# Second attention of a fused block: transposed residual sum built by products, and three query products ahead of the first scores

**Profiler page.** How to read it: one execution, slowest core, us unless ns; L and a number is a source line. 1 busy time by engine, 2 the same in 40 slices (tenths; PEclk the granted TensorE clock), 3 DMA queues, 4 the chain that set the end, 5 groups by cost and what they waited for, 6 DMA issues and landing times.

```text
span 70.2 us, 1317 instructions; the slowest of 8 cores (69.4 to 70.2 us)
## 1 busy us (share of the span) xinstructions
PE 61.3 (87%) x436; PEld 36.5 (52%) x436; DVE 47.6 (68%) x121; ACT 39.1 (56%) x144; POOL 27.0 (38%) x41
## 2 busy tenths in 40 slices
PE   5999997799978899997998999997998998988530
PEld 1334657466644477433752797784555544345300
DVE  0084989697999689969499835568898944092340
ACT  0710339999996869843493211999999411031200
POOL 6421022998989994040000300058858600003000
PEclk9999999999999999999999999999999999999999
DMA  0999999997998100000000000000000000000003
GB/s 5 281 96 161 231 390 410 384 175 106 252 284 321 72 8 0 0 0 0 9 0 0 0 0 0 0 0 0 9 0 0 0 0 0 0 0 0 0 31 118
DMA packets 2247, 5.87 MB, mean 84 GB/s; under 512 B 385, under 2 KB 833, under 8 KB 1986
## 3 DMA queue, kind: packets, MB, share of 16 engines
q1 hardware_dynamic: 1952, 5.65, 30.1%
q10 hardware_dynamic: 290, 0.15, 0.7%
HBM read 5.54 MB, written 0.26 MB: 83 GB/s over the span
## 4 chain that ended last, share of the span: by engine, by line
PE 52%; DVE 26%; ACT 8%; issue 5%; POOL 3%; DVEq 1%; ACTq 0%; POOLq 0%
PE SC L215 9%; PE SC L191 9%; PE PT L234 6%; PE SC L338 6%; DVE probt L693 4%; DVE nmax L682 4%; PE O L279 3%; PE O L322 3%; ACT prob L491 3%; PE A L279 2%; DVE bn L617 2%; POOL rs L878 2%; PE PT L471 2%; PE SC L394 2%; PE A L322 2%
## 5 line engine op out<-in xcount | busy, mean ns | idle before, releaser
L493 ACT ACTIVATE prob<-SC,nmax 128x128 f32<-128x128 f32 x32 | 11.3, 458 | 2.8 <-DVE nmax L682 2.8
L682 DVE TENSOR_REDUCE nmax<-SC 128x4 f32<-128x512 f32 x16 | 10.7, 683 | 3.2 <-PE SC L215 3.1
L878 POOL TENSOR_TENSOR rs<-ve,halfm 128x1 f32<-128x1 f32 x4 | 2.5, 622 | 20.5 <-DVE ve L621 20.5
L491 ACT ACTIVATE prob<-SC,nmax 128x128 f32<-128x128 f32 x32 | 9.2, 468 | 2.0 <-DVE nmax L682 2.0
L883 POOL TENSOR_TENSOR prob<-prob,prec 128x512 f32<-128x512 f32 x7 | 7.2, 1040 | 7.9 <-DVE prec L687 7.9
L234 PE MATMUL PT<-w,prob 128*128 128x128 f32 x56 | 9.1, 285 | 0.9 <-POOL prob L883 0.4
L693 DVE COPY probt<-PT 128x512 f32<-128x512 f32 x14 | 9.5, 679 | 0.4 <-PE PT L234 0.3
L493 ACT ACTIVATION_READ_ACCUMULATOR prob<-SC,nmax 128x1 f32 x32 | 9.3, 299 | 0.0
L234 PEld LDWEIGHTS PT<-w,prob 128*128 128x128 f32 x56 | 5.9, 140 | 4.9 <-ACT prob L491 1.7
L191 PE MATMUL SC<-warm_src 128*128 128x512 bf16 x19 | 7.2, 539 | 0.9 <-POOL warm_src L920 0.9
L215 PE MATMUL SC<-k,q 64*128 64x256 f32 x32 | 4.3, 399 | 0.5 <-ACT prob L491 0.5
(11 more groups left out here) (170 smaller groups left out, 113.8 us busy)
## 6 DMA issues: line engine op xcount, KB each, us to landing
wf<-in_wf SPq DMA_DIRECT2D x2, 512.0 KB, 9.2
wq<-in_wq SPq DMA_DIRECT2D x1, 1024.0 KB, 11.3
wo<-in_wo SPq DMA_DIRECT2D x1, 1024.0 KB, 15.6
wkv<-in_wkv SPq DMA_DIRECT2D x1, 512.0 KB, 10.9
wlow<-in_wlow SPq DMA_DIRECT2D x1, 272.0 KB, 15.5
x<-in_x SPq DMA_DIRECT2D x1, 256.0 KB, 2.9
ctxn<-in_ctxn SPq DMA_DIRECT2D x1, 256.0 KB, 9.2
ctxt<-in_ctxt SPq DMA_DIRECT2D x1, 256.0 KB, 11.0
```

The costliest lines, as they stand in the source:

```text
L491: last = act.activation(out, src, ACT.Exp, bias=nmax[:, n, h:h + 1])
L493: last = act.activation(out, src, ACT.Exp, bias=nmax[:, n, h:h + 1], accum_out=psum_[:, n - BANKS, h:h + 1])
L682: dve.tensor_reduce(nmax[:, n, :], SC[n % S_BANKS][:, :].rearrange("p (h j) -> p h j", h=BH), AX_X, ALU.max, negate=True).then_inc(S["nmax ...
L878: pool.tensor_tensor(rs[:, n:n + 1], ve[:, n:n + 1], halfm[:, :], ALU.pow).then_inc(S["rs"], 1)
```

**Starting point.**

| | before |
|---|---|
| median of 3 runs | 72.06 us |
| profiled execution, its own time | 72.0 us |
| its span, slowest core (core 3) | 70.2 us |
| spans of the eight cores | 69.4 to 70.2 us |
| mean granted TensorE clock | 0.992 to 1.000 |
| busy PE, VectorE, ScalarE, GpSimd | 61.3, 47.6, 39.1, 27.0 us |
| DMA | 5.87 MB, busy mostly before 24 us |

**Task.**

```python
x = x + tanh(g_xattn[0]) * L0_xattn(layernorm(x), ctx)          # 8 heads, four windows of 128 columns
x = x + tanh(g_ffn[0])   * L0_ffn(layernorm(x))                 # fp8-quantised linear layer
#   q = clip(z / scale, -448, 448) rounded to fp8; out = q * output_scale
x = x + tanh(g_xattn[1]) * L1_xattn(layernorm(x), ctx)          # 32 query heads, 8 key heads of 16
#   xn = x * rsqrt(mean(x * x) + eps) * ln_w
#   q, k, v = xn @ wq.T, ctx @ wk.T, ctx @ wv.T
#   attn = softmax(q @ k.T / 4); out = (attn @ v) @ wo.T
x = x + tanh(g_ffn[1])   * L1_ffn(layernorm(x))                 # low rank, 8 gated experts
```

**Patch.** The transposed `x2` is no longer made from `x2`. TensorE multiplies `x1` by the identity into the same PSUM regions while VectorE still works on the fp8 layer, and later adds the clipped fp8 output times `gid`, the identity scaled by gate times output scale. `zu` and `zq` become float32, and the clip runs in two halves. `x2` itself is still computed on VectorE, for the statistics and the last residual. Of the dummy products, five become two and nine are dropped. The last of the four chunks of the column mean of `wq1` moves behind the fp8 layer's product, and its copy `wmean` moves on ScalarE behind the load of the exponential's table. The products of the third query come ahead of the first scores, with the mean terms and `rsb` between them; a third PSUM bank holds them.

```diff
-        zu = sb("zu", [P, DM], BF16); zq = sb("zq", [P, DM], BF16)
+        zu = sb("zu", [P, DM]); zq = sb("zq", [P, DM]); gid = sb("gid", [P, P])
-        WQ1_MEAN, WLOW_MEAN, RSB = SC[3], PT[1], PT[0]
+        WQ1_MEAN, WLOW_MEAN, RSB = SC[3], PT[1], SC[3]
-        Y, YQT, Z, XHT, XLT, UP = [SC[1], SC[0]], [SC[1], PT[1]], ...
-        QP1, O1 = [A, O], [A, O]
+        Y, YQT, Z, XHT, XLT, UP = [SC[1], SC[0]], [PT[0], PT[1]], ...
+        QP1, O1 = [A, O, PT[0], A], [A, O]
...
 # TensorE
             pe.wait_ge(S["zeroed"], 6)
+            for c in range(NCH - 1):
+                wq1_mean_mm(c)
+            pe.wait_ge(S["x1"], 1)
             for c in range(NCH):
-                pe.wait_ge(S["wq1"], c + 1)
-                last = mm(WQ1_MEAN[:, :], share[:, :], wq1[:, c, :], start=c == 0, stop=c == NCH - 1)
-            last.then_inc(S["wq1_mean"], 1)
-            warm(5, A)
+                mm(XHT[c // 2][:, c % 2 * P:(c % 2 + 1) * P], x1[:, c * P:(c + 1) * P], ident, start=c % 2 == 0, stop=False)
+            warm(2, A)
...
+            wq1_mean_mm(NCH - 1)
             pe.wait_ge(LD["wlow"], 16)
...
-            warm(9, O)
+            pe.wait_ge(S["gid"], 1)
             for c in range(NCH):
-                pe.wait_ge(S["x2"], c // 2 + 1)
-                last = pe.transpose(XHT[c // 2][:, c % 2 * P:(c % 2 + 1) * P], x2[:, c * P:(c + 1) * P], ident)
+                pe.wait_ge(S["zq"], c // 2 + 1)
+                last = mm(XHT[c // 2][:, c % 2 * P:(c % 2 + 1) * P], zq[:, c * P:(c + 1) * P], gid[:, :], start=False,
+                          stop=c % 2 == 1)
...
-            q1_mm(0)
-            q1_mm(1)
+            for rep in range(2):
+                for c in range(NCH):
+                    q1_mm(rep, c)
+            q1_mm(2, 0)
+            q1_mm(2, 1)
+            q1_mean(0)
+            pe.wait_ge(S["rs"], 3)
+            mm(RSB[:, 0:P], rs[:, 2:3].to_broadcast([P, P]), ident, start=True, stop=True).then_inc(S["rsb_mm"], 1)
+            q1_mm(2, 2)
+            q1_mm(2, 3)
+            q1_mean(1)
             score_pair(BANKS)
-            q1_mm(2)
+            q1_mean(2)
             score_pair(BANKS + 2)
-            q1_mm(3)
+            for c in range(NCH):
+                q1_mm(3, c)
+            q1_mean(3)
...
 # ScalarE
+            act.wait_ge(S["fac"], 2)
+            act.activation(gid[:, :], ident, ACT.Copy, scale=fac[:, F_GOUT:F_GOUT + 1]).then_inc(S["gid"], 1)
...
-            act.wait_ge(S["wq1_mean"], 1)
-            act.activation(wmean[:, :], WQ1_MEAN[:, :], ACT.Copy).then_inc(S["wmean"], 1)
             act.wait_ge(S["fac"], 5)
...
             act.activation(spare[:, :], halfm[:, :], ACT.Exp)
+            act.wait_ge(S["wq1_mean"], 1)
+            act.activation(wmean[:, :], WQ1_MEAN[:, :], ACT.Copy).then_inc(S["wmean"], 1)
...
 # VectorE
-            dve.wait_ge(S["zu"], 2)
-            clip(zq[:, :], zu[:, :]).then_inc(S["zq"], 1)
-            dve.wait_ge(S["zq"], 1)
-            for at in halves:
+                dve.wait_ge(S["zu"], h + 1)
+                clip(zq[:, at], zu[:, at]).then_inc(S["zq"], 1)
+            for h, at in enumerate(halves):
+                dve.wait_ge(S["zq"], h + 1)
```

More of the change, by code:

```diff
@@ L130, in flamingo_block @@
         O0, O0T, ON0T = [O[:, 0:P], A[:, 0:P]], [O[:, P:2 * P], A[:, P:2 * P]], PT[0]
-        WQ1_MEAN, WLOW_MEAN, RSB = SC[3], PT[1], PT[0]
+        WQ1_MEAN, WLOW_MEAN, RSB = SC[3], PT[1], SC[3]
         WO, LOWP, LS = SC[0], PT[0], SC[1]
-        Y, YQT, Z, XHT, XLT, UP = [SC[1], SC[0]], [SC[1], PT[1]], [A, SC[2]], [SC[1], SC[0]], [A, O], [SC[2], PT[1]]
-        QP1, O1 = [A, O], [A, O]
+        Y, YQT, Z, XHT, XLT, UP = [SC[1], SC[0]], [PT[0], PT[1]], [A, SC[2]], [SC[1], SC[0]], [A, O], [SC[2], PT[1]]
+        QP1, O1 = [A, O, PT[0], A], [A, O]
         LD = {n: sem("ld_" + n) for n in ("x", "mask1", "cst", "w0", "ctxn", "maskb", "wf8", "wf8_late", "wo0", "ctxt", "wkv1",
                                           "wq1", "wo1", "wlow", "wup")}
-        S = {n: sem(n) for n in """warm_set zeroed wq1_mean wmean mud wlow_mean wlow_c rsb_mm rsb mrow bn mv ve rs gain inv fac lim bqs identb erow
+        S = {n: sem(n) for n in """warm_set zeroed gid wq1_mean wmean mud wlow_mean wlow_c rsb_mm rsb mrow bn mv ve rs gain inv fac lim bqs identb erow
              xln0 k0_mm q0_mm k0 q0 v0_mm v0 kv1_mm v1 k1b ws wa wm wt wt_dve wu wu_dve wq8 wq1
@@ L208, in score_pair @@
                         pe.wait_ge(S["k1b"], 1)
+                    if b == 2:
+                        pe.wait_ge(S["rsb"], 1)
                     queries, keys = q1[:, b // 2, :], k1b[:, :, :]
@@ L229, in transposes @@
                 if n == BANKS:
-                    pe.wait_ge(S["rsb"], 1)
+                    pe.wait_ge(S["q1"], 3)
                 if n == BANKS + 1:
@@ L274, in values @@
                         pe.wait_ge(S["o1"], pair - 1)
-                    if b == 0 or b == 2:
-                        pe.wait_ge(S["q1"], 3 + pair)
+                    if b == 0:
+                        pe.wait_ge(S["q1"], REP)
                 for h in range(BH):
@@ L314, in queries0_mm, with wq1_mean_mm, q1_mm, q1_mean @@
                 mm(Q0P[n][:, at], w0[:, WQ0:WQ0 + P], xln0[:, at], start=True, stop=True).then_inc(S["q0_mm"], 1)
[L316 to L320, removed]
-                    pe.wait_ge(S["xht"], c // 2 + 1)
[L322 to L331, removed]
+            def wq1_mean_mm(c):
+                pe.wait_ge(S["wq1"], c + 1)
+                last = mm(WQ1_MEAN[:, :], share[:, :], wq1[:, c, :], start=c == 0, stop=c == NCH - 1)
+                if c == NCH - 1:
+                    last.then_inc(S["wq1_mean"], 1)
+            def q1_mm(rep, c):
+                if rep == 3 and c == 0:
+                    pe.wait_ge(S["q1"], 1)
+                if rep == 0:
+                    pe.wait_ge(S["xht"], c // 2 + 1)
+                mm(QP1[rep][:, 0:P], wq1[:, c, rep * P:(rep + 1) * P], xht[:, c, :], start=c == 0, stop=False)
+            def q1_mean(rep):
+                if rep == 0:
+                    pe.wait_ge(S["wmean"], 1)
+                    pe.wait_ge(S["mud"], 1)
+                mm(QP1[rep][:, 0:P], wmean[:, rep * P:(rep + 1) * P], mud[:, :], start=False, stop=True)\
+                    .then_inc(S["q1_mm"], 1)
             def wo_mm(rep):
@@ L655, in queries1 @@
                 dve.wait_ge(S["q1_mm"], rep + 1)
-                dve.tensor_tensor(q1[:, rep, :], QP1[rep % 2][:, 0:P], rsb[:, :], ALU.mult).then_inc(S["q1"], 1)
+                dve.tensor_tensor(q1[:, rep, :], QP1[rep][:, 0:P], rsb[:, :], ALU.mult).then_inc(S["q1"], 1)
             def last_sums(n):
```

**Forecast.** The prediction took ScalarE's exponentials, dated by the first scores, as the bound: products 0.5 us earlier, then 4.1 us of products, exponentials 0.5 us later, 0.3 carried: 72.06 + 0.3 = 72.36; likeliest 72.35 us, range 71.8 to 72.7.

**Outcome.** Run time stayed within half a per cent, up by 0.36%.

| | before | after |
|---|---|---|
| median of 13 runs | 72.08 us | 72.34 us |
| ratio to before (95% interval) | | 1.0036 (1.0026 to 1.0046) |
| profiled execution's span | 70.2 us | 70.7 us |
| spans of the eight cores | 69.4 to 70.2 us | 69.9 to 70.7 us |

What follows compares the result with a forecast made beforehand.

Steps and rivals of the forecast that it cites:

- ScalarE's rotation sets the pace: Second attention, from its first scores: ScalarE runs six blocks without idle time in 8.23 us, 1.37 each; reciprocals on VectorE wait.
- The sum in PSUM brings the query products forward by 0.5 us: Ahead of the second attention: x2's addition leaves the way to xht, so query products start near 38.2, 0.5 us earlier.
- The products before the first scores take 15 times 0.27 us, 4.1 us: On PE: twelve products, two mean terms and the broadcast put the first scores at 42.3, where they started at 41.74.
- Only part of the delay reaches the end, as VectorE and PE have slack: From the second attention to the end: exponentials start 0.5 us later, but only 0.3 us is carried to the end.
- The second pair of scores and the fourth query come about 0.6 us earlier, but wait afterwards: Second attention on PE: both come about 0.6 us earlier, but then wait on ScalarE.
- The two-part float32 clip costs about 0.2 us and delays only the statistics: On VectorE: clipping float32 in two halves adds about 0.2 us, delaying only the statistics, which are needed later.
- The rival: the rotation is held by PE and VectorE, 71.7 us: Second attention: earlier second pair and fourth query shorten the chain, ScalarE's late start is absorbed; faster by over 0.2%: 0.25.

**Why the prediction was right.**

The kernel was forecast 0.3 us slower, at 72.35 us, and became 0.26 us slower, 72.34 us against 72.08, ratio 1.0036 (1.0026 to 1.0046). The main cause is that the first scores of the second attention start 0.32 us later, as four more query products stand ahead of them, and that ScalarE's eight blocks of exponentials, which begin with them and run without a gap (one copy of 0.42 us stands among them), carry that delay to the end. Two sizes in the sum were off, in opposite directions. Times called "from zs" below are counted from VectorE's copy of the second half of the fp8 product, which the change does not move.

- **ScalarE's rotation sets the pace.** Held. Its first six blocks took 8.22 us after and 8.23 before, with no idle time between; in 11 us of the stage ScalarE is busy for all 11.00 in both kernels, PE for 10.36 before and 9.34 after. Over the kernel before, the changed one and four variants, the first scores moved by -0.13, 0, +0.17, +0.32, +0.69 and +0.89 us, and the first output half by -0.17, 0, +0.17, +0.27, +0.69 and +0.88; from the one to the other pass 25.14 to 25.24 us on every core of every one of them.
- **The sum in PSUM brings the query products forward by 0.5 us.** Held for the first of them: 0.56 us. But the second half of xht was done only 0.32 us earlier (4.09 us from zs against 4.41), and PE stood for some 0.3 us before the first query's third product. The kernel before with nothing changed but the order of the query products took 72.75 us, and its first scores start 0.37 us later than those of the changed kernel, which took 72.34: with this order, that is what the sum in PSUM is worth.
- **The products before the first scores take 15 times 0.27 us, 4.1 us.** The kind was right, the size was not. Queued behind one another they take 0.22 us each, the fifteen 3.35 us, and from the first of them to the first scores it is 3.88 us, PE's waits included. The 0.27 came from a row of four products that shows 1.16 us, or 0.29 each, and was read as stretched over the two halves of xht. But in the kernel before the third query's four products show 1.16 us as well, at 42.80, with all their inputs long there: the first record behind idle time shows 0.38 us where the others show 0.28, and the last one ends 0.17 us after the next product has started. So the first scores came 0.32 us later and not the 0.56 us between 42.3 and 41.74.
- **Only part of the delay reaches the end, as VectorE and PE have slack.** This step failed. The forecast carried 0.3 of 0.5 us. With four more products put ahead of the first scores of the kernel before, 0.89 us went in and 0.88 us came out, 73.06 us for 72.11; in the changed kernel 0.32 went in and 0.27 came out. ScalarE had no idle time to give, and what the others wait for is ScalarE: an idle 0.26 us of VectorE ahead of a reciprocal is the sign of that, and was read as room to spare. That a delay taken too large and a share taken too small made a number so near the measured one is luck.
- **The second pair of scores and the fourth query come about 0.6 us earlier, but wait afterwards.** Held: both start 0.58 us earlier from zs, and in the changed kernel the third pair of scores then waits 0.9 us for the exponentials, a wait that the kernel before does not show. From the waits of PE between 36 and 60 us (waited for, total us, times, longest):

```profile
PE SC L217 <- ACT prob L511: 0.9, 1, 0.9
```

- **The two-part float32 clip costs about 0.2 us and delays only the statistics.** Held: the reciprocal root of the statistics starts 0.20 us later, and no product waits for it in the changed kernel. On the size the Trainium skill, "VectorE: DVE Perf Modes", "Mode 2×_2P" and "Mode 4×_2P", gives two results a cycle for a one-source operation on float32 in SBUF and four for bf16. The traces agree in the ratio: 256 columns of float32 take 0.29 us, and 512 of bf16 took 0.29 us before.
- **The rival: the rotation is held by PE and VectorE, 71.7 us.** It fell. With four more products put ahead, the second pair of scores came 1.1 us later than with the real third query moved ahead, and the ends differed only by the 0.2 us between their first scores.

The sum in PSUM without the new order gains little. With the third query put back behind the first scores of the changed kernel, the first products still start 0.56 us earlier than before the change, but the first scores only 0.13 us. PE stands idle for 0.52 us there, until the broadcast of the root, ScalarE's copy of it and VectorE's product have delivered the first query; and the broadcast is late because it stands behind the second query's products, not because the root is late, which was done 0.36 us before it. That kernel took 71.98 us against 72.05 for the kernel before (0.9983, 0.9967 to 1.0000; in another comparison 0.9979, 0.9962 to 0.9996), so it gains 0.1 to 0.15 us at the edge of the interval, and the third query ahead of the first scores loses about 0.4.

What was not tried: this last kernel with the broadcast ahead of the second query's last products, where the root is just ready. That this would give back some 0.3 of the 0.52 us of idle PE is an estimate from those 0.36 us, not shown.

**What to carry to other kernels.**

Where an engine runs a rotation without a gap, its first instruction dates the end: put only what that instruction needs ahead of it, and fill later waits with the rest. Look for the engine that has no idle time in the stage and not for the one that the chain names most; before the change the chain was 52% PE, 26% VectorE and 8% ScalarE, though ScalarE was the one without a gap. Where an engine waits at the end of a chain, look at what stood ahead of the chain's first instruction on its own engine: here it was the order of products, not a late input. And time a product by the start-to-start distance inside a queue, since a group's duration holds the tail of its last one.

**What the runs showed of the hardware.**

The load of ScalarE's exponential table took 1.28 us (36.06 to 37.34) and the next activation stood at 37.36, so the switch cost 1.3 us in all. The Trainium skill, "ScalarE: Activation LUTs", "What ACT_TABLE_LOAD costs", measures the load itself the same, about 1,283 ns, and adds a drain of about 1,380 ns; in this trace there is no gap for one on either side, since the activation ahead of the load ended at 36.04, and the measurement decides. By the page's drain, as an estimate, `wmean` would have been ready over 1 us later.
